# Gated recurrence on eight cores: (z-1)*h on VectorE, the low part of U for z ahead of the state's low part, seeds, casts and outputs in smaller pieces

## The diff under test

- The activation that makes keep = sigmoid(-sum) is gone. VectorE makes minus_s = (z - 1)*h in one operation, which stands between rh and rh_lo and waits for z; the signs of what uses s are turned. A fourth row of scales (MINUS_BACK) and its register go too.
- TensorE: u_lo's products of h_hi for z stand ahead of the wait for h_lo. Two projections instead of one stand ahead of the wait for rh_lo, and the order of the projections is another.
- ScalarE: seeds of the banks and casts of x (x_hi) are made in halves of a chunk, behind r_guess instead of between tanh and r_guess; the seeds of chunk 1 come ahead of step 0, and the cast of chunk 1 between step 0's z and tanh.
- VectorE: outputs are made each step for the step before, between h_hi and hi_less_s, instead of for 4 steps at once behind rh_hi; x_lo comes in eighths of a chunk instead of quarters. rh_hi no longer stands behind a wait for h_new; the wait is taken ahead of rh. r is the second operand of rh, h the first.

```diff
-            def rh_low(t):
+            def rh_low_and_minus_s(t):
+                h_old = h_all[:, t - 1]
+                dve.wait_ge(h_made, h_count(t - 1))
                 dve.wait_ge(r_ready, t)
-                combine(rh[:], r, h_all[:, t - 1], ALU.mult).then_inc(rh_made, 1)
+                combine(rh[:], h_old, r, ALU.mult).then_inc(rh_made, 1)
+                dve.wait_ge(gates_ready, z_count(t))
+                nc.vector.scalar_tensor_tensor(out=minus_s[:], in0=z[:], scalar=1.0, in1=h_old, op0=ALU.subtract,
+                                               op1=ALU.mult).then_inc(s_made, 1)
                 dve.wait_ge(rh_made, rh_count(t))
                 combine(rh_lo[:], rh[:], rh_hi[:], ALU.subtract).then_inc(rh_lo_ready, 1)
...
-                rh_low(t)
-
-                dve.wait_ge(gates_ready, keep_count(t))
-                combine(s[:], keep[:], h_old, ALU.mult).then_inc(s_made, 1)
+                rh_low_and_minus_s(t)
                 dve.wait_ge(gates_ready, hh_guess_count(t))
                 z_times(q_guess[:], hh_guess[:]).then_inc(s_made, 1)
                 dve.wait_ge(s_made, q_guess_count(t))
-                combine(h_hi[:], s[:], q_guess[:], ALU.add).then_inc(h_made, 1)
+                combine(h_hi[:], q_guess[:], minus_s[:], ALU.subtract).then_inc(h_made, 1)
+                finish(t - 1)
                 dve.wait_ge(h_made, h_hi_count(t))
-                combine(hi_less_s[:], h_hi[:], s[:], ALU.subtract).then_inc(h_made, 1)
+                combine(hi_less_s[:], h_hi[:], minus_s[:], ALU.add).then_inc(h_made, 1)
...
-                dve.wait_ge(h_made, h_count(t))
                 dve.wait_ge(r_guess_ready, t)
                 combine(rh_hi[:], r_guess[:], h_hi[:], ALU.mult).then_inc(rh_made, 1)
...
-                project(todo, products[:1])
+                project(todo, products[:2])
                 pe.wait_ge(rh_lo_ready, t)
                 times_u(t, H, u_hi, rh_lo, last=True).then_inc(hh_summed, 1)
-                project(todo, products[1:])
+                project(todo, products[2:])
...
                 times_u_framed(t + 1, Z, u_hi, "h_hi")
+                times_u_framed(t + 1, Z, u_lo, "h_hi")
                 pe.wait_ge(h_lo_ready, t + 1)
                 times_u(t + 1, R, u_hi, h_lo, last=True).then_inc(r_summed, 1)
-                times_u_framed(t + 1, Z, u_lo, "h_hi")
                 times_u_framed(t + 1, Z, u_hi, "h_lo").then_inc(z_summed, 1)
...
                 act.wait_ge(z_summed, t + 1)
-                if t:
-                    nc.scalar.activation(keep[:], sums(t, Z), ACT.Sigmoid, scale=minus_back_z).then_inc(gates_ready, 1)
                 nc.scalar.activation(z[:], sums(t, Z), ACT.Sigmoid, scale=back_z).then_inc(gates_ready, 1)
...
-                if at == X_HI_STEP and c + 2 < CHUNKS:
-                    take_x_hi(c + 2)
-                if at in SEED_STEPS and c + 1 < CHUNKS:
-                    seed(c + 1, SEED_STEPS[at])
 
                 if 0 < t < T - 1:
                     act.wait_ge(r_guess_summed, t)
...
+                if at in X_HI_STEPS and c + 2 < CHUNKS:
+                    take_x_hi(c + 2, X_HI_STEPS[at] * HALF, HALF)
+                if at in SEED_STEPS and 0 < c < CHUNKS - 1:
+                    g, half = SEED_STEPS[at]
+                    seed(c + 1, g, half * HALF, HALF)
...
+            def finish(t):
+                if t % CHUNK == 0:
+                    dve.wait_ge(x_loaded[t // CHUNK], 16)
+                result(y_sb[:, t], h_all[:, t], x_sb[:, t]).then_inc(y_ready, 1)
```

More of the change, by code:

```diff
@@ L44 @@
 U_TOP, U_BITS_MAX = 14, 22
-F32_BIAS, F32_ONE, F32_EXPONENT, F32_SIGN = 127, 1 << 23, 255 << 23, -(1 << 31)
+F32_BIAS, F32_ONE, F32_EXPONENT = 127, 1 << 23, 255 << 23
 MARKING, WARM_BOUND, WARM_V, WARM_XW = 8, 4, 1, 2
@@ L96, in gated_recurrence @@
         exponent = sb("exponent", [P, 3], I32)
-        OF_U, OF_SUM, BACK, MINUS_BACK = range(4)
-        scales = sb("scales", [P, 4, 3], I32)
+        OF_U, OF_SUM, BACK = range(3)
+        scales = sb("scales", [P, 3, 3], I32)
         v_plain = sb("v_plain", [P, 3, NC * B])
@@ L112, in gated_recurrence @@
         z = sb("z", [P, NC, B])
-        keep = sb("keep", [P, NC, B])
         r_guess, hh_guess = sb("r_guess", [P, NC, B]), sb("hh_guess", [P, NC, B])
         rh, rh_lo = sb("rh", [P, NC, B]), sb("rh_lo", [P, NC, B], F16)
-        s, q, q_guess = sb("s", [P, NC, B]), sb("q", [P, NC, B]), sb("q_guess", [P, NC, B])
+        minus_s = sb("minus_s", [P, NC, B])
         hi_less_s = sb("hi_less_s", [P, NC, B])
+        q, q_guess = sb("q", [P, NC, B]), sb("q_guess", [P, NC, B])
         x_plus_s = sb("x_plus_s", [P, NC, B])
@@ L214, in gated_recurrence @@
         h_made, h_lo_ready = sem("h_made"), sem("h_lo_ready")
-        def keep_count(t):
-            return 3 * t - 1
         def z_count(t):
-            return 3 * t if t else 1
+            return 2 * t if t else 1
         def hh_guess_count(t):
-            return 3 * t + 1
+            return 2 * t + 1
         def rh_hi_count(t):
@@ L237, in q_count, with part_count @@
         def q_count(t):
-            return 4 * t + 1 if t else 2
+            return 4 * t + 1
         def h_count(t):
             return 4 * t + 2
+        def part_count(c):
+            return c + 1 if c < 2 else 2 * c
         x_plus_s_ready = sem("x_plus_s_ready")
@@ L246, in gated_recurrence @@
         SEEDING = (Z, H, R)
-        SEED_STEPS = {0: H, 1: R, 3: Z}
-        X_HI_STEP = 13
-        X_LO_STEPS = (1, 2, 4, 5)
+        SEED_STEPS = {-1: (H, 0), 0: (H, 1), 1: (R, 0), 3: (R, 1), 4: (Z, 0), 5: (Z, 1)}
+        X_HI_STEPS = {12: 0, 13: 1}
+        HALF = CHUNK // 2
+        X_LO_STEPS = range(1, 9)
         PRODUCTS = [(g, m, part, k) for g, part in
-                    ((H, HI_HI), (R, HI_HI), (H, LO_HI), (R, LO_HI), (R, HI_LO), (H, HI_LO),
-                     (Z, HI_HI), (Z, LO_HI), (Z, HI_LO))
+                    ((H, HI_HI), (H, LO_HI), (R, HI_HI), (R, LO_HI), (Z, HI_HI), (Z, LO_HI),
+                     (R, HI_LO), (H, HI_LO), (Z, HI_LO))
                     for m in range(NC) for k in range(NC)]
@@ L267, in gated_recurrence @@
                 FILLERS[t] = (c, PRODUCTS[start:end])
-        GROUPS = [(t0, GROUP) for t0 in range(0, T - GROUP, GROUP)] + [(T - GROUP, GROUP - 1), (T - 1, 1)]
-        GROUP_ENDS = {t0 + n - 1: (t0, n) for t0, n in GROUPS}
         STORES = [(c * CHUNK, CHUNK) for c in range(CHUNKS - 1)]
@@ L291, in _ @@
             for t0, n in STORES:
-                sp.wait_ge(y_ready, 1 + [a + b for a, b in GROUPS].index(t0 + n))
+                sp.wait_ge(y_ready, t0 + n)
                 sp.dma_start(out[:, t0:t0 + n], y_sb[:, t0:t0 + n]).then_inc(y_stored, 16)
@@ L304, in _ @@
                                     ALU.subtract).then_inc(x_lo_ready[0], 1)
-            pool.wait_ge(scales_ready, 4)
+            pool.wait_ge(scales_ready, 3)
             nc.gpsimd.tensor_scalar(u_hi[:, H], u_raw[:, H], scale_of(OF_U, H), None,
@@ L342, in project @@
                         if part == HI_HI:
-                            pe.wait_ge(seeded[g], c + 1)
+                            pe.wait_ge(seeded[g], part_count(c))
                             if g == H or c == 0:
-                                pe.wait_ge(x_hi_ready, c + 1)
+                                pe.wait_ge(x_hi_ready, part_count(c))
                             if c == 0:
@@ L351, in project @@
                         elif part == HI_LO and (g == R or c == 0):
-                            pe.wait_ge(x_lo_ready[c], 1 if c == 0 else CHUNK // GROUP)
+                            pe.wait_ge(x_lo_ready[c], 1 if c == 0 else len(X_LO_STEPS))
                     mm = nc.tensor.matmul(chunk_sums(c, g, m), weights[:, g, k, m * P:(m + 1) * P],
@@ L462, in _, with take_x_hi, seed @@
         def _(act):
-            def take_x_hi(c):
+            def take_x_hi(c, start=0, n=CHUNK):
                 act.wait_ge(x_loaded[c], 16)
-                nc.scalar.copy(chunk_of(x_hi, c), chunk_of(x_sb, c)).then_inc(x_hi_ready, 1)
-            def seed(c, g):
+                part = slice(c * CHUNK + start, c * CHUNK + start + n)
+                nc.scalar.copy(x_hi[:, part], x_sb[:, part]).then_inc(x_hi_ready, 1)
+            def seed(c, g, start=0, n=CHUNK):
                 read = (c - 1) * CHUNK
@@ L473, in seed @@
                     act.wait_ge(ready, count)
-                nc.scalar.copy(pre[c % 2][g][:].rearrange("p t m b -> p t (m b)"),
+                nc.scalar.copy(pre[c % 2][g][:, start:start + n].rearrange("p t m b -> p t (m b)"),
                                v[:, g].rearrange("p m b -> p (m b)").unsqueeze(1).to_broadcast(
-                                   [P, CHUNK, NC * B])).then_inc(seeded[g], 1)
+                                   [P, n, NC * B])).then_inc(seeded[g], 1)
             def seed_guess(j, g, skip=0):
@@ L497, in _ @@
             nc.scalar.preload_act_table(ACT.Sigmoid)
-            act.wait_ge(scales_ready, 4)
```

(63 more changed lines are left out.)

## What the kernel has to compute

```python
vz = video @ C_z + b_z; vr = video @ C_r + b_r; vh = video @ C + b
xz, xr, xh = seq @ W_z, seq @ W_r, seq @ W          # all steps
def step(h, (xzt, xrt, xht)):
    z  = sigmoid(xzt + h @ U_z + vz)
    r  = sigmoid(xrt + h @ U_r + vr)
    hh = tanh(xht + r * h @ U + vh)
    h  = (1.0 - z) * h + z * hh
    return h, h
return x + swapaxes(all h)
```

## The kernel as it stood

| What | Before |
|---|---|
| Time, median of 3 runs | 149.52 us (149.44 to 149.64) |
| Profiled execution: its own time | 149.62 us |
| Profiled execution: span of the slowest core (all: 145.5 to 147.8) | 147.8 us |
| TensorE matmul (PE) busy | 137.5 us, 93% |
| VectorE (DVE) busy | 112.6 us, 76%, 680 instructions |
| ScalarE (ACT) busy | 76.1 us, 51%, 430 instructions |
| Weight load (PEld) busy | 111.5 us, 75% |
| Granted TensorE clock, mean over the cores' spans | 0.965 to 0.977 |

### Its profile

The page is one execution under the profiler, slowest core; times in us unless marked ns, Lnnn a source line. Parts: engine busy times, 40 slices in busy tenths (PEclk is TensorE's granted clock), DMA queues, the critical chain, the costliest instruction groups (busy, mean ns, idle before and its releaser), DMA issues.

```text
span 147.8 us, 7218 instructions; the slowest of 8 cores (145.5 to 147.8 us)
## 1 busy us (share of the span) xinstructions
PE 137.5 (93%) x2967; PEld 111.5 (75%) x2967; DVE 112.6 (76%) x680; ACT 76.1 (51%) x430; POOL 3.5 (2%) x7
## 2 busy tenths in 40 slices
PE   7579999999999999999999999999999899998982
PEld 2268998878888878788888788888887667776661
DVE  0543738888787888888788888887887878787873
ACT  3034346655555576555546566554545454545451
POOL 1007000000000000000000000000000000000000
PEclk9965599999999999999999999999999999999999
DMA  4998000000000020000000100000000100000100
GB/s 120 220 279 297 11 0 4 9 4 0 4 4 0 7 75 0 4 7 0 7 4 0 71 9 0 7 4 7 0 4 4 73 4 4 0 4 0 62 4 18
DMA packets 2913, 4.94 MB, mean 33 GB/s; under 512 B 704, under 2 KB 832, under 8 KB 2880
## 3 DMA queue, kind: packets, MB, share of 16 engines
q1 hardware_dynamic: 2880, 4.48, 9.8%
HBM read 3.43 MB, written 1.05 MB: 30 GB/s over the span
## 4 chain that ended last, share of the span: by engine, by line
PE 80%; DVE 7%; DMA 4%; ACT 3%; issue 2%; SPq 1%; DVEq 0%
PE pre L324 25%; PE pre L354 18%; PE pre L316 17%; PE r_ps L332 9%; PE hh_ps L332 5%; DMA c_raw<-c 4%; PE pre L365 3%; DVE rh L629 2%; DVE rh_lo L629 2%; PE hh_ps L373 2%; ACT r_ps L524 2%; DVE frames L629 1%; PE r_ps L373 1%; SPq L280 1%; ACT x_hi L466 0%
## 5 line engine op out<-in xcount | busy, mean ns | idle before, releaser
L324 PE MATMUL pre<-frames,u_hi 128*128 128x48 f16 x1008 | 60.3, 183 | 0.0
L324 PE MATMUL pre<-frames,u_lo 128*128 128x48 f16 x756 | 48.7, 183 | 0.0
L324 PEld LDWEIGHTS pre<-frames,u_hi 128*128 128x128 f16 x1008 | 43.2, 96 | 0.0
L324 PEld LDWEIGHTS pre<-frames,u_lo 128*128 128x128 f16 x756 | 32.4, 96 | 0.0
L544 ACT ACTIVATE hh_ps<-pre 128x32 f32<-128x32 f32 x64 | 11.7, 182 | 23.1 <-PE pre L316 21.2
L558 ACT ACTIVATE r_guess<-r_ps 128x32 f32<-128x32 f32 x62 | 12.2, 198 | 15.2 <-PE r_ps L332 15.2
L524 ACT ACTIVATE r_ps<-pre 128x32 f32<-128x32 f32 x63 | 11.5, 182 | 15.8 <-PE pre L316 14.4
L316 PE MATMUL pre<-rh_lo,u_hi 128*128 128x16 f16 x252 | 16.3, 173 | 3.1 <-DVE rh_lo L629 2.8
L316 PEld LDWEIGHTS pre<-rh_lo,u_hi 128*128 128x128 f16 x252 | 10.4, 96 | 10.9 <-DVE rh_lo L629 8.8
L332 PEld LDWEIGHTS r_ps<-frames,u_hi 128*128 128x128 f16 x248 | 10.5, 96 | 10.5 <-DVE frames L629 4.1
L629 DVE SCALAR_TENSOR_TENSOR rh<-r_ps,h_all 128x32 f32<-128x32 f32 x63 | 12.0, 191 | 7.5 <-ACT r_ps L524 6.5
(11 more groups left out here) (60 smaller groups left out, 201.3 us busy)
## 6 DMA issues: line engine op xcount, KB each, us to landing
x_sb<-x_t SPq DMA_DIRECT2D x4, 256.0 KB, 8.5
u_raw<-u SPq DMA_DIRECT2D x3, 256.0 KB, 3.7
c_raw<-c SPq DMA_DIRECT2D x3, 256.0 KB, 6.2
w_raw<-w SPq DMA_DIRECT2D x3, 256.0 KB, 7.7
out<-y_sb SPq DMA_DIRECT2D x3, 256.0 KB, 2.1
out<-y_sb SPq DMA_DIRECT2D x1, 192.0 KB, 2.1
out<-y_sb SPq DMA_DIRECT2D x1, 48.0 KB, 1.5
small_sb<-small SPq DMA_DIRECT2D x1, 19.0 KB, 5.6
```

The lines of the kernel that those rows point to most:

```text
L324: mm = nc.tensor.matmul(out_wide, weights[:, g, k, m * P:(m + 1) * P], framed[name][:, k, part], start=False, stop=False, skip_group_check ...
```

## Measured

New time over old: 1.033, so slower.

The changed kernel takes 154.45 us (154.25 to 154.68, 4 runs) beside 149.51 us of the kernel before (149.44 to 149.64, 4 runs): a ratio of 1.033, with a 95% interval of 1.0312 to 1.0348. It is 4.9 us slower, where 0.3 us faster was forecast, and it lies outside the range.

A forecast was written before the change was run, and what follows sets the result against it. The prediction took a loop of waits, 62 steps of about 1.974 us, as the bound; gains 0.5 + 0.1 less losses 0.3 and 0.1 gave about 0.2 to 0.3 us off 149.52 us: 149.2 us, range 148.3 to 150.2 us.

The forecast's parts named there:

- a loop of waits: Each of 62 steps: rh_lo's products, tanh, q, h_lo, h_lo's products, r, rh, rh_lo; 1.97 us undisturbed, no engine's work.
- the list of what the loop can lose: Losses priced for minus_s between rh and rh_lo: 0.3 us over the steps and 0.1 us on step 1.
- strongest way to a slower kernel: z reaches VectorE 0.02 us later each step, rh_lo waits behind minus_s: 1.2 us less 0.5 us won, ending at 150.2 us.
- The gain of q: On VectorE, hi_less_s moves up 0.07 us and no longer holds q back some 0.05 us in some steps: 0.5 us won.
- minus_s between rh and rh_lo: On VectorE, minus_s waits for z; rh_lo still starts 0.22 us behind rh, no slack; 0.005 us a step, 0.3 us, allowed.
- the 0.1 us allowed there: Loss put on step 1, where z's products all come behind r's and minus_s waits for z: 0.1 us.
- the scale row: The fourth row of scales left out, at the kernel's start: a gain of 0.1 us at most.

## Looking back

### Why the prediction was wrong

**The main cause.** The kernel went from 149.51 to 154.45 us because the change put a second wait ahead of rh (r*h on VectorE), for h_new's semaphore, which is met long before. The built program then has the wait for r on an instruction of its own, and rh behind it. In the trace that instruction starts 0.22 us after r's sigmoid, where rh started before, and rh only 0.07 us behind it: 0.28 to 0.29 us after r's sigmoid in place of 0.21 to 0.22 us. As rh stands on the loop that sets every step, that comes to 4.7 us in 62 steps (0.4 us of it in one late step), less what the rest of the loop wins. Shown by adding that line alone to the kernel before (153.99 us, 2.9% slower), by undoing it in the changed kernel, which puts that wait back ahead of rh_hi (149.98 us), and by swapping the two waits in the changed kernel (149.57 us), each beside 149.78 us of the kernel before.

**What bounds the kernel: right.** The prediction said that a step is a loop of waits of 1.97 us and that work taken off the engines lies beside it. Busy times fell by 2.4 to 6.7 us on three engines, and the time rose; with the two waits swapped they were down as far, and the time was that of the kernel before. (The 1.974 us a step are 122.4 us, from the first group of rh_lo's products to the last group; the 122.5 us that the prediction names run to the last single product.)

**The step that failed: the list of what the loop can lose.** The prediction priced only minus_s there and counted rh as starting where it always had, behind r's sigmoid. The wait moved ahead of rh was not in the sum at all; it was a line of the change that seemed free because it waits for nothing. What it left out was 4.7 us, against 0.4 us of losses that it listed. It also named the wrong strongest way to a slower kernel: z coming 0.02 us a step late for minus_s. In the changed kernel rh_lo starts 0.227 us behind rh in the mean, before 0.226 us; and minus_s was there in the kernels with the wait undone or swapped, which take the time of the kernel before.

The trace of before held a hint. rh_hi (r_guess times h's high part) had two waits written in that same order, for h_new and then for r_guess. In a step of it r_guess starts at 57.19 us and ends at 57.39, h_new ends at 57.40, and rh_hi starts only at 57.49, 0.30 us behind r_guess; rh with its one wait starts 0.22 us behind r. The end of h_new was then already 0.09 us past, where rh_lo starts 0.03 us after the end of rh, on which it waits. The change took that wait off rh_hi, where it cost nothing, and gave it to rh, where it did.

**The gain of q: right, its size in part by luck.** The prediction expected 0.5 us from q no longer held back by hi_less_s. Before, 8 of the steps have q 0.28 us behind tanh instead of 0.22 us, 8 x 0.06 = 0.5 us. With the wait undone, or with the waits swapped, no step has one, and the other steps have q a little sooner too, 0.9 to 1.0 us in all; but h_lo then starts 0.222 us behind q instead of 0.215 us, which takes 0.4 to 0.5 us back and was not foreseen.

**minus_s between rh and rh_lo: right in the sum, not in the parts.** 0.005 us a step was allowed. With the wait undone or swapped, rh to rh_lo takes 0.238 to 0.239 us in the mean of 62 steps where it took 0.226 us before, 0.8 us in all, as minus_s starts 0.13 us behind rh and not 0.11 us; and rh_lo to its products got shorter, 0.242 and 0.240 us where it was 0.249 us, 0.4 to 0.5 us back. That leaves 0.3 to 0.4 us, what was allowed, but the second part was not in the prediction. In step 1 rh to rh_lo takes 0.33 us instead of 0.22 us, the 0.1 us allowed there. The steps together take 122.2 us from the first start of rh_lo's products to the last group's, before 122.4 us. So without the wait the loop gains the 0.2 us that the prediction's gains and losses leave, and the kernels come out even: 1.0019 (0.9987 to 1.0052) and 0.9988 (0.9966 to 1.0010). The 0.1 us that the prediction gave the scale row at the start can't be read from any run: the first of rh_lo's products come at 20.5 to 22.7 us on the cores before and at 20.4 to 23.0 us with the waits swapped.

**The stages behind the cost.** The Trainium skill, "Perfetto Trace Analysis", section "Per-engine timelines", draws an instruction that the sequencer handles alone as waiting in the sequencer itself, which fetches the next one only afterwards, while an operation of VectorE or ScalarE waits in a queue of its own behind the sequencer. By that, rh is fetched and passed on only once r's wait is over when that wait stands alone, and is ready beforehand when it carries the wait itself. The traces agree: the instruction of its own runs 0.22 us behind r's sigmoid and rh 0.066 us behind that, in the median; with the waits swapped it runs 0.43 us ahead of rh and rh needs 0.215 us from r's sigmoid. What fills the 0.07 us they don't show.

The Trainium skill, "VectorE: DVE Perf Modes", section "The DRAIN you can't avoid", reports eight copies with a semaphore after each as slow as eight with one at the end, and says that "the semaphore costs nothing extra here". That case, copies in a row, is in no run here; on this loop one added wait, with no operation added, makes a kernel 2.9% slower, and the measurement decides.

### What to carry to other kernels

On a loop bound by latency, count the waits ahead of each operation on it: one wait should ride on the operation, and it should be the one that ends last. Where a second wait is needed, have it on an operation off the loop, or write it so that the early one becomes the instruction of its own (here: the wait that ends last written first), and look at the built program, or at the chain of the trace, to see which wait went where. When a change removes busy time and the kernel gets slower, compare the loop leg by leg, start to start; sums of idle time mix slack with cost, and an engine's share of the chain (20% in slow and fast kernels alike) doesn't tell the loss.

### What the runs showed that was not expected

A wait that is already met costs about 0.07 us when it pushes the late wait off the operation, and nothing that can be measured when it stands ahead itself.

Three single steps are late, at the same places of the program (steps that start near 27, 88 and 109 us), on all eight cores, in the changed kernel, in the changed kernel with only rh's operands turned back, and in the kernel before with the one added wait, which all have r's wait on an instruction of its own; no such step appears in the kernel before or in the changed kernel with the wait undone or swapped. In the changed kernel they take 2.12, 2.40 and 2.30 us in place of 2.03 us, about 0.7 us together, with VectorE idle; where that wait alone was added they take 2.19 to 2.20 us, about 0.5 us together. In the step of 2.40 us, rh starts 0.44 us behind the instruction that waits for r instead of 0.07 us, so this delay is part of the 4.7 us. They are part of the measured difference and follow the same condition, but what they are was not tried and stays open.
